# A transformer layer with routed experts on one core: another order of work in the close of the last batch

## The diff under test

On GpSimd the gather of tile 4 is issued ahead of the scatter of tile 0. On ScalarE the rows of the last batch are normalised half before and half after the copy of tile 0's transposed product, ahead of the weight copies of tile 2. On VectorE the list of tile 0 is read before the split of its gate weights; the statistics come ahead of product 0; the table of used tiles and the modulation of the rows ahead of the split of tile 1's up weights; and the choice of expert ahead of the output of tile 0. On TensorE the five loads of expert numbers, which stood together ahead of the first transposes of a product, become single loads: one in step 11 of the last attention, the others just ahead of their use; and gate 1 comes ahead of down 0.

```diff
--- before.py
+++ after.py
@@ -627,9 +627,9 @@
                 pool.wait_ge(o_by_row, HEADS * B)
                 gather_residual(1)
                 gather(3)
+                gather(4)
                 scatter(0)
                 gather_residual(2)
-                gather(4)
                 scatter(1)
                 gather_residual(3)
                 pool.wait_ge(zeros_stored, 32)
@@ -855,11 +855,12 @@
                 A(spark[:, :], ident[0:1, 0:1], ACT.Silu)
                 silu(0)
                 rows_hi(1, 1)
+                close_norm(B - 1, first_half)
                 evacuate_a(0)
+                close_norm(B - 1, second_half)
                 early_split((2, "gate"))
-                close_norm(B - 1)
+                silu(1)
                 early_split((2, "up"))
-                silu(1)
                 close_t(B - 1)
                 rows_hi(0, 2)
                 close_lg(B - 1)
@@ -1294,8 +1295,8 @@
                         if (b, s) == (B - 1, TABLE_AT):
                             full_tiles()
                         if (b, s) == (B - 1, FIRST_GATE + 1):
+                            read_list(0, 1, 1)
                             early_split((0, "gate"))
-                            read_list(0, 1, 1)
                         if (b, s) == (B - 1, FIRST_UP + 1):
                             early_split((0, "up"))
                         if s == first_row["rms"] and b == 0:
@@ -1311,21 +1312,21 @@
                 c = B - 1
                 close_x1(c, 0)
                 close_x1(c, 1)
+                close_stats(c)
                 product(0)
-                close_stats(c)
-                early_split((1, "up"))
+                close_nmr(c)
                 rows_lo(1, 1)
-                close_nmr(c)
+                used_tiles(EARLY - 1)
                 close_half_h2(c, 0)
                 close_half_h2(c, 1)
-                used_tiles(EARLY - 1)
+                early_split((1, "up"))
                 early_split((2, "gate"))
                 product(1)
                 early_split((2, "up"))
                 rows_lo(0, 2)
+                close_route(c)
                 wait(dve, row_pool, "xh", B - 1)
                 output(0, 0, 0)
-                close_route(c)
                 close_slot(c)
                 product(2)
                 other_tiles()
@@ -1575,6 +1576,16 @@
                     pe.wait_ge(exped, STEPS * b + s + 1)
                     T.matmul(O[hh % 2][0:DH + 1, :], va[b % 2][:, t, hh // HPG, :], prob[:, s % 2, :],
                              start=(t == 0), stop=(t == TPB - 1)).then_inc(pved, 1)
+
+                e_pe = {}
+
+                def load_expert(i):
+
+                    if i == 0:
+                        pe.wait_ge(first_table, 1)
+                    if i == 1:
+                        pe.wait_ge(early_table, 1)
+                    e_pe[i] = expert(mybir.EngineType.PE, i)
 
                 spare(X[2], 28)
                 for step in in_order[:before_attention]:
@@ -1627,6 +1638,8 @@
                             turn_o(b, 0)
                         if (b, s) == (B - 1, 10):
                             list_rows(1, B - 2)
+                        if (b, s) == (B - 1, 11):
+                            load_expert(0)
                         if close and s == CLOSE_T[b]:
                             close_t(b - 1)
                         for c, at_ in ROUTE[b]:
@@ -1703,13 +1716,12 @@
                 close_wo(c, 1, 1)
                 up(0, 0)
                 transpose_rows(0, 1, 1)
-                pe.wait_ge(w_loaded[2], 16 * E)
-                e_pe = [expert(mybir.EngineType.PE, i) for i in range(EARLY)]
                 pe.wait_ge(o_live, 2 * c + 2)
                 transpose_a(0)
+                gate(1, 1)
                 wait(pe, close_dve, "x1_1", c)
+                pe.wait_ge(w_loaded[2], 16 * E)
                 down(0, e_pe[0])
-                gate(1, 1)
                 close_t(c)
                 transpose_rows(1, 0, 2)
                 up(1, 1)
@@ -1721,13 +1733,17 @@
                 close_prefix(c)
                 count(c)
                 transpose_rows(1, 1, 3)
+                load_expert(1)
                 down(1, e_pe[1])
+                load_expert(3)
                 full_gate(3)
                 transpose_a(2)
                 transpose_rows(2, 0, 4)
                 full_up(3)
+                load_expert(2)
                 down(2, e_pe[2])
                 list_rows(LATER, B)
+                load_expert(4)
                 full_gate(4)
                 transpose_a(3)
                 full_up(4)
```

## The program it belongs to

```python
mod = (_silu(L0_c) @ L0_wmod).reshape(4, 6, 1, -1)
sa, ca, ga, sb, cb, gb = (mod[:, i] for i in range(6))     # ga, gb: kept at least 0.25 from zero
h = _layernorm(x) * (1 + ca) + sa
x = x + ga * attention(h)          # RMS norm, 4 heads of 64, 2 key/value groups, out @ Wo.T, + h
h = _layernorm(x) * (1 + cb) + sb
e = argmax(h @ router_w)           # one of 8 experts for each row
y = (silu(h @ gate_w[e]) * (h @ up_w[e])) @ down_w[e]      # 256 -> 512 -> 256
out = x + gb * y
```

## Where the time went without the edit

| | |
|---|---|
| time, median of 3 runs | 365.73 us (364.89 to 367.41) |
| the profiled execution's time | 366.97 us |
| its span in the trace | 364.9 us |
| TensorE busy | 315.7 us (87%) |
| VectorE busy | 241.5 us (66%) |
| ScalarE busy | 196.7 us (54%) |
| GpSimd busy | 147.6 us (40%) |
| chain that ended last, by engine | PE 67%, DVE 11%, ACT 11%, issue 7% |

### Profiler output for the unedited kernel

The page is one execution under the profiler, slowest core; times in us unless marked ns, Lnnn a source line. Parts: engine busy times, 40 slices in busy tenths (PEclk is TensorE's granted clock), DMA queues, the critical chain, the costliest instruction groups (busy, mean ns, idle before and its releaser), DMA issues.

```text
span 364.9 us, 5407 instructions
## 1 busy us (share of the span) xinstructions
PE 315.7 (87%) x1523; PEld 219.7 (60%) x1524; DVE 241.5 (66%) x561; ACT 196.7 (54%) x364; POOL 147.6 (40%) x125
## 2 busy tenths in 40 slices
PE   3888867979989799899998885899999999999990
PEld 1565434644566346565464444765688888888870
DVE  5695754855376456585557787488687877887740
ACT  1766646367646755655435724623475675567610
POOL 5106550153426460014101125133766777676641
PEclk9999999989999899999999989699999999999996
DMA  6715452794550309413102412312333233332320
GB/s 210 281 48 173 109 209 99 267 382 175 147 184 4 101 29 291 151 48 107 53 3 72 144 43 89 101 40 63 101 103 91 79 106 87 106 106 73 86 74 0
DMA packets 28906, 42.26 MB, mean 116 GB/s; under 512 B 3113, under 2 KB 20525, under 8 KB 28884
## 3 DMA queue, kind: packets, MB, share of 16 engines
q1 hardware_dynamic: 23220, 30.05, 24.9%
q0 software_dynamic: 4048, 11.15, 10.5%
q10 hardware_dynamic: 1616, 0.80, 0.7%
HBM read 33.18 MB, written 11.82 MB: 123 GB/s over the span
## 4 chain that ended last, share of the span: by engine, by line
PE 67%; DVE 11%; ACT 11%; issue 7%; POOL 1%; POOLq 0%; DVEq 0%; ACTq 0%
PE bank L1652 16%; PE bank L1576 12%; PE bank L1677 11%; PE bank L1370 6%; PE bank L1451 4%; PE bank L1563 3%; PE bank L1564 3%; PE bank L1670 3%; ACT qa L736 3%; PE bank L1504 2%; PE bank L1408 2%; ACT prob L845 2%; ACT w_down L724 1%; PE bank L1644 1%; PE bank L1383 1%
## 5 line engine op out<-in xcount | busy, mean ns | idle before, releaser
L1576 PE MATMUL bank<-prob,va 128*65 128x512 f32 x128 | 68.9, 623 | 13.5 <-ACT prob L845 13.4
L999 DVE TENSOR_REDUCE neg_max<-bank 128x1 f32<-128x512 f32 x64 | 41.2, 686 | 21.0 <-PE bank L1451 20.5
L1563 PE MATMUL bank<-qa,ka 128*128 128x512 f32 x64 | 51.0, 796 | 0.4 <-DVE qb L993 0.3
L845 ACT ACTIVATE prob<-bank 128x512 f32<-128x512 f32 x64 | 37.6, 592 | 21.4 <-PE bank L1564 21.1
L1677 PE MATMUL bank<-w_down,o_row 128*128 x184 | 45.6, 393 | 2.2 <-ACT o_row L670 2.2
L610 POOL DMA_INDIRECT out_dram<-mod_a,idx x23 | 31.3, 1361 | 39.4 <-DVE mod_a L1230 37.8
L1677 PEld LDWEIGHTS bank<-w_down,o_row 128*128 128x128 f32 x184 | 35.7, 196 | 9.6 <-issue 4.2
L665 ACT ACTIVATE prob<-bank 128x512 f32<-128x512 f32 x23 | 13.8, 599 | 46.9 <-PE bank L1652 39.7
L595 POOL DMA_INDIRECT va<-h_d,idx x23 | 28.6, 1245 | 18.9 <-DVE idx L1159 12.4
L1576 PEld LDWEIGHTS bank<-prob,va 128*65 128x65 f32 x128 | 15.4, 143 | 23.4 <-issue 10.5
L1564 PE MATMUL bank<-qb,kb 68*128 68x512 f32 x64 | 25.9, 405 | 0.0
(11 more groups left out here) (242 smaller groups left out, 744.6 us busy)
## 6 DMA issues: line engine op xcount, KB each, us to landing
w_gate<-L_ffn_gate_w_dram SPq DMA_DIRECT2D x8, 512.0 KB, 8.0
w_up<-L_ffn_up_w_dram SPq DMA_DIRECT2D x8, 512.0 KB, 8.9
w_down<-L_ffn_down_w_dram SPq DMA_DIRECT2D x8, 512.0 KB, 7.8
xh_d<-w_down SPq DMA_DIRECT2D x4, 512.0 KB, 5.2
x<-xh_d SPq DMA_DIRECT2D x4, 512.0 KB, 6.3
res_d<-mod_d SPq DMA_DIRECT2D x1, 2048.0 KB
res_d<-x SPq DMA_DIRECT2D x4, 512.0 KB, 3.0
h_d<-crow SPq DMA_DIRECT2D x4, 512.0 KB, 3.3
```

The costliest lines, as they stand in the source:

```text
L845: A(prob[:, s % 2, :], ST[s % 2][:, :], ACT.Exp, scale=SCALE).then_inc(exped, 1)
L999: V.tensor_reduce(neg_max[:, i:i + 1], X[2 + i % 2][:, :], AX.X, ALU.max, negate=True).then_inc(prep_dve.sem, 1)
L1563: T.matmul(ST[s % 2][:, :], ka[b % 2][:, hh // HPG, c], qa[b % 2][:, hh, :], start=True, stop=False)
L1576: T.matmul(O[hh % 2][0:DH + 1, :], va[b % 2][:, t, hh // HPG, :], prob[:, s % 2, :], start=(t == 0), stop=(t == TPB - 1)).then_inc(pved, 1)
```

## On the chip

Faster: a run takes 0.54% less time than it did.

| | before | after |
|---|---|---|
| median time (20 runs each) | 367.15 us (364.89 to 369.55) | 364.9 us (362.61 to 366.73) |
| ratio, 95% interval | | 0.9946 [0.9924, 0.9968] |
| span of the profiled execution | 364.9 us | 363.4 us |

The change made the kernel 0.54% faster, about 2.0 us (0.0054 x 367.15), with 1.2 to 2.8 us inside the interval. The forecast was 2.9 us, to 362.8 us; it started from 365.73 us, the median of the three runs known then, where the 20 runs give 367.15 us.

A forecast was written before the change was run, and what follows sets the result against it. TensorE was taken to bound the stretch from 257 us to the end, so gains in the last batch's close arrive in full. Weighing 3.5 us with the clock held and about 2 without gave 362.8 us, range 360.8 to 365.2.

The forecast's parts named there:

- the loads were the stall: Close of last batch: TensorE's five expert loads hold product 0's transposes back 3.20 us; single between matmuls, expected mostly hidden.
- the 3.5 us forecast for this case: The gain expected at the end if TensorE keeps its clock, weighed against about 2 us without.
- VectorE did what was forecast: Last batch: 1.23 us weight split goes behind the normalised rows, tile table fills VectorE's gap; modulated rows about 231.5, not 234.5.
- the sum: Close of last batch: modulated rows at about 231.5 us instead of 234.5, gate 2 3 to 4 us earlier with clock kept.
- the strongest way to a kernel slower than before: Pause moved before first gate halves TensorE's clock for gate 0, output projection, up 0: about 3 us lost, about 366.5 us.
- A second fall at 230 us: TensorE's clock halving again behind the remaining pauses (about 1.3 and 1 us), leaving only 1.5 to 2 us of gain.
- the forecast's counter-case: The slower outcome: clock halved from gate 0 through up 0, about 3 us lost; with small load stalls about 366.5 us.
- the forecast's lower case: Clock halves again behind the remaining pauses in the close of the last batch: about 2 us gained.
- The judgement that the early list read by itself gives almost nothing at the end: Attention: it takes most of a 1.69 us TensorE wait, but VectorE stays occupied until the last head's normalisation at 217.57 us.

## Afterwards

### Why the gain came, and why it was smaller than forecast

"The way to the end" below runs from one event ahead of the change, the choice of expert for the third batch, to the end of the trace.

Main cause of the gain: TensorE's five loads of expert numbers no longer stand in one block. In the block they held TensorE for 3.8 us in front of the transposes of tile 0's product. With only the loads made single in the old kernel, that transpose came 3.06 us sooner and the way to the end was 2.36 us shorter in the trace; with the loads put back into one block in the new order (at full clock up to that point), the way was 3.03 us longer. The forecast had this right: the loads were the stall, and as single loads between matmuls they nearly vanish. The size rests on the traces. In measured time the loads made single in the old kernel gave 1.0 us, 0.9972 [0.9938, 1.0006], which does not exclude no change; and with the block put back into the new order nine of ten runs took longer than all four with single loads, at medians of 365.08 and 362.79 us (with 366.68 and 366.94 us for the kernel before beside them).

The new order adds to that. With TensorE's clock held by spare transposes (below), the whole change shortened the way to the end by 4.14 us, 1.78 us more than the loads alone and more than the 3.5 us forecast for this case; in measured time, the kernel with them took 0.9895 of the kernel before, about 3.9 us less (0.0105 x 366.94). VectorE did what was forecast: the rows of the last batch are modulated ahead of tile 1's weight split, and the tile table fills the gap in front of them. Which of the moved operations gives how much of the 1.78 us was not tried.

The step that failed is the cost of TensorE's clock, which the sum left out at the first gate. The forecast saw that reading the list early would move TensorE's pause from attention to just before the first gate and that the clock might halve there, but it kept this out of the sum, as the strongest way to a kernel slower than before (about 3 us lost, 366.5 us against 365.73). In the trace of the changed kernel it is what happens. TensorE waits 2.17 and 1.00 us for VectorE's normalisation of the last two heads, the granted clock falls to 0.50, the first gate takes 2.91 us instead of 1.64, and the residual add of the last batch starts 2.2 us later than before. A second fall at 230 us, the only one that the forecast counted, was priced at 1.5 to 2 us and costs some 0.6 us more (2.80 less 2.17, below). With 27 spare transposes in the pause and nothing else altered, the clock stayed at 1.00, the first gate took 1.64 us, the way to the end became 2.80 us shorter (2.17 us of it at the residual add), and the kernel took 362.79 us, 0.9895 [0.9839, 0.9951] of the kernel before, against 0.9946 [0.9924, 0.9968] for the change itself. So in the traces 4.14 us were gained and 2.80 us lost to the clock, which leaves 1.34 us; the measured times show 2.0 us. That the kernel did not end slower, as the forecast's counter-case had it, is because the gain was larger than the loss. That the forecast's lower case, about 2 us left, came out near the measured gain is luck: it was made of a smaller gain and of another, dearer fall of the clock.

The Trainium skill, "TensorE: Matmul & The Clock Gate", section "What's actually happening", says that "the default state is throttled, and activity releases the throttle". The trace agrees: the same gate ran at 0.50 behind the pause and at 1.00 with transposes of no use in it.

The judgement that the early list read by itself gives almost nothing at the end held: alone in the old kernel it measured 0.9990 [0.9964, 1.0015]. But the reason, that VectorE is occupied anyway until the last head is normalised, was incomplete. It made the residual add 1.65 us later there as well; only the block of loads behind it hid that. In the changed kernel, where the block is gone, the delay shows: tile 0's product is transposed 2.17 us later than with the clock held. So the two parts of the change do not add up as if each stood alone.

Nor is the early list read the only way to the slow gate. With the list read put back behind the weight split, and all else changed, the first gate still took 2.35 us and the kernel 0.9932 [0.9898, 0.9966] of before, not to be told from the change; its trace is 1.27 us shorter on the way to the end and has no second fall. In that trace the clock had not fallen in attention (1.00 at 212 to 215 us); in the traces of the kernel before and of the kernel with only single loads it had (0.50 at 212 to 215 us), and there the first gate ran at full clock, in 1.64 us. A fall in attention was free: the residual add started 13.79 and 13.80 us after the event with it, and 13.84 us in both traces that kept the clock at 1.00 up to there. The last head was normalised 9.69 to 9.75 us after the choice of expert of the third batch in all seven traces, and up to there VectorE's rows show no wait on TensorE. A fall at the gate is paid.

Open: each kernel has one trace, and how often the clock falls at the first gate in other executions is not shown. Of the changed kernel's 20 runs, the seven with a mean granted clock of 0.980 to 0.982 took 362.6 to 364.3 us, and the thirteen with 0.968 to 0.977 took 364.2 to 366.7 us; the four with spares had 0.983. This fits a price for the clock, but a mean does not say where it fell. Nor is a short run one without the fall: the traced run with the list read put back took 362.55 us with a slow first gate, and 1.5 us of its lead over the traced run of the changed kernel (365.46 us) arose ahead of the event, at 206.2 against 207.7 us. Such differences ahead of the change, up to 2 us between traces, are in all measured times, and their cause was not looked for. The times alone would not settle how the gain divides among the parts, since their intervals overlap; that reading rests on the traces.

### What to carry to other kernels

When work is taken off an engine's path, ask where the engine will stand idle next: if that pause comes in front of TensorE work on the critical path, the slower clock behind it belongs in the sum, not in the tail. A few matmuls without use can fill such a pause, as long as they end before the awaited result is there. Loads of registers belong one by one between matmuls that are already queued, not in a block behind a wait.

### What the runs showed of the hardware

Five register loads in a row stopped TensorE for 3.82 us in the kernel before and for 3.71 us in the new order with spare transposes, so by estimate about 0.75 us of stop for each (3.8 / 5); behind slower matmuls, with only the list read moved, the stop was 2.79 us. Single ones between matmuls left small idle gaps: one of 0.35 us in the changed kernel, ahead of a full-precision gate, and two of 0.39 and 0.36 us with only the loads made single.

A pause of similar length need not lower the clock: behind a wait of 1.69 us in attention it fell to 0.50 in the kernel before, behind one of 1.33 us at the same place, with the list read put back, it stayed at 1.00. And a lower clock can hide: three microseconds at 0.50 in attention moved the residual add by no more than 0.05 us (13.79 and 13.80 against 13.84).
